# Expert tiles turned two ahead instead of one, with a ring of three banks for the first layer's output

### What is the reference?

```python
def _L0_ffn_ref(x, Wr, br, W1, b1, W2, b2):        # x: 4 x 1024 x 128, normalised
    scores = jnp.einsum('bsd,de->bse', x, Wr) + br
    _, topk_idx = jax.lax.top_k(scores, 2)
    ...                                            # weights: softmax over the two
    for i in range(8):
        xi = x * indicator[..., i:i + 1]
        h = jax.nn.relu(jnp.einsum('bsd,dh->bsh', xi, W1[i]) + b1[i])   # 128 -> 512
        yi = jnp.einsum('bsh,hd->bsd', h, W2[i]) + b2[i]                # 512 -> 128
        out = out + yi * weights[..., i:i + 1]
    return out

x = x + 0.5 * ffn(layernorm(x))
x = x + attention(layernorm(x))                    # 16 heads of 8
x = x + 0.5 * ffn(layernorm(x))
```

### What was edited?

The turned input gets three buffers and two PSUM banks (3 and 4), and each turn is made two tiles ahead. To free bank 3, the first layer's chunks go round banks 0 to 2, and TensorE waits until ScalarE has read the chunk three before.

```diff
+TSLOTS = 3
+HBANKS = 3
...
-        xst = carve([P, 2, ST])
+        xst = carve([P, TSLOTS, ST])
...  VectorE
-                    dve.tensor_copy(xst[:, N % 2, :], bank[4][:, 0:ST]).then_inc(xst_full, 1)
+                    dve.tensor_copy(xst[:, N % TSLOTS, :], bank[HBANKS + N % 2][:, 0:ST]).then_inc(xst_full, 1)
...
-                turned(0)
+                for n in range(TSLOTS - 1):
+                    turned(n)
                 for n in range(NST):
-                    if n + 1 < NST:
-                        turned(n + 1)
+                    if n + TSLOTS - 1 < NST:
+                        turned(n + TSLOTS - 1)
                     if n:
                         rows(n - 1)
...  ScalarE
-                        act.activation(hid[:, N % 2, c, :], bank[c][:, 0:ST], ACT.Relu,
+                        act.activation(hid[:, N % 2, c, :], bank[(N * HC + c) % HBANKS][:, 0:ST], ACT.Relu,
...  TensorE
                     pe.wait_ge(xs_in[N % XSLOTS], 16 * (N // XSLOTS + 1))
-                    if N:
-                        pe.wait_ge(xst_full, N)
+                    if N >= 2:
+                        pe.wait_ge(xst_full, N - 1)
+                    to = bank[HBANKS + N % 2]
                     for j in range(SUB):
-                        mm = pe.transpose(bank[4][:, j * P:(j + 1) * P], xs[:, N % XSLOTS, j, 0:D], ident[:, :])
+                        mm = pe.transpose(to[:, j * P:(j + 1) * P], xs[:, N % XSLOTS, j, 0:D], ident[:, :])
...
-                turn(0)
+                for n in range(TSLOTS - 1):
+                    turn(n)
                 for n in range(NST):
                     N = f * NST + n
-                    if n + 1 < NST:
-                        turn(n + 1)
+                    if n + TSLOTS - 1 < NST:
+                        turn(n + TSLOTS - 1)
                     pe.wait_ge(xst_full, N + 1)
                     pe.wait_ge(w_full, N + 1)
                     for c in range(HC):
-                        pe.matmul(bank[c][:, 0:ST], wbuf[:, N % 2, c * P:(c + 1) * P], xst[:, N % 2, :],
+                        k = N * HC + c
+                        if k >= HBANKS:
+                            pe.wait_ge(relu_done, k - HBANKS + 1)
+                        pe.matmul(bank[k % HBANKS][:, 0:ST], wbuf[:, N % 2, c * P:(c + 1) * P], xst[:, N % TSLOTS, :],
                                   start=True, stop=True).then_inc(h_full, 1)
```

### What does the profiler show before the change?

How to read it: one execution, slowest core, us unless ns; L and a number is a source line. 1 busy time by engine, 2 the same in 40 slices (tenths; PEclk the granted TensorE clock), 3 DMA queues, 4 the chain that set the end, 5 groups by cost and what they waited for, 6 DMA issues and landing times.

```text
span 972.9 us, 16478 instructions
## 1 busy us (share of the span) xinstructions
PE 802.4 (82%) x5445; PEld 420.8 (43%) x5445; DVE 472.4 (49%) x1769; ACT 736.4 (76%) x987; POOL 339.8 (35%) x405
## 2 busy tenths in 40 slices
PE   3319969998768877998788898999889879999992
PEld 3318858876522222222122221232212248888882
DVE  5776612266655565332645345433524357622353
ACT  0016748865379989999888999999999946888881
POOL 2572777735520121010110010200272143776552
PEclk9999979999989999999999999999999979999997
DMA  8321332322011000000000000005011011332424
GB/s 254 92 80 46 107 89 85 101 71 80 7 47 44 1 1 1 1 2 1 1 2 1 1 2 1 2 1 173 16 54 45 12 44 50 105 109 84 150 80 130
DMA packets 65017, 52.77 MB, mean 54 GB/s; under 512 B 7766, under 2 KB 58759, under 8 KB 64928
## 3 DMA queue, kind: packets, MB, share of 16 engines
q1 hardware_dynamic: 55840, 34.72, 12.9%
q0 software_dynamic: 9088, 16.94, 5.3%
HBM read 29.56 MB, written 23.90 MB: 55 GB/s over the span
## 4 chain that ended last, share of the span: by engine, by line
PE 51%; DVE 20%; ACT 17%; issue 9%; POOL 2%; DMA 1%; ACTq 0%; POOLq 0%; DVEq 0%; SPq 0%
ACT arena L1284 16%; PE psum L1330 12%; PE psum L1343 11%; PE psum L1429 11%; PE psum L1415 4%; PE psum L1362 2%; DVE XN L830 2%; PE psum L1391 2%; PE psum L1373 2%; PE psum L1309 2%; DVE stats L822 2%; PE psum L1318 1%; DVE oT L1011 1%; DVE X L964 1%; PE psum L1368 1%
## 5 line engine op out<-in xcount | busy, mean ns | idle before, releaser
L1284 ACT ACTIVATE arena<-psum 128x1024 f32<-128x1024 f32 x512 | 476.3, 1091 | 43.2 <-PE psum L1415 42.9
L1429 PE MATMUL psum<-arena,V 128*16 128x512 f32 x2048 | 275.6, 611 | 13.8 <-DVE oT L1011 13.2
L738 POOL DMA_INDIRECT sorted_x<-XN,dest x128 | 124.9, 976 | 169.2 <-DVE dest L892 131.8
L1257 ACT ACTIVATE arena<-psum,arena 128x256 f32<-128x256 f32 x312 | 138.4, 474 | 40.5 <-PE psum L1330 40.3
L1330 PE MATMUL psum<-arena 128*128 128x256 f32 x624 | 153.4, 390 | 1.7 <-ACT arena L1249 1.0
L1343 PE MATMUL psum<-arena 128*128 128x256 f32 x624 | 150.6, 385 | 0.0
L1415 PE MATMUL psum<-weights 32*128 32x512 f16 x1024 | 102.9, 392 | 39.3 <-ACT arena L1284 33.3
L746 POOL DMA_INDIRECT chosen_y<-own,y_at x108 | 105.8, 980 | 79.5 <-DVE own L988 54.7
L1330 PEld LDWEIGHTS psum<-arena 128*128 128x128 f32 x624 | 115.7, 196 | 16.4 <-DVE arena L981 2.4
L1343 PEld LDWEIGHTS psum<-arena 128*128 128x128 f32 x624 | 115.0, 194 | 13.9
L1415 PEld LDWEIGHTS psum<-weights 32*128 32x128 f16 x1024 | 26.0, 91 | 161.7 <-ACT arena L1284 129.2
(11 more groups left out here) (167 smaller groups left out, 763.6 us busy)
## 6 DMA issues: line engine op xcount, KB each, us to landing
xs<-sorted_x SPq DMA_DIRECT2D x78, 130.0 KB, 2.2
weights<-chosen_y SPq DMA_DIRECT2D x5, 1024.0 KB, 5.2
weights<-in_L_ffn_W_dram SPq DMA_DIRECT2D x2, 2048.0 KB, 9.0
weights<-in_L_ffn_W_dram SPq DMA_DIRECT2D x16, 256.0 KB, 6.4
sorted_x<-zeros SPq DMA_DIRECT2D x23, 130.0 KB, 2.9
sorted_x<-XN,dest POOLq DMA_INDIRECT x128, 2.3
weights<-chosen_y SPq DMA_DIRECT2D x1, 2048.0 KB, 8.4
chosen_y<-own,y_at POOLq DMA_INDIRECT x108, 2.3
```

What stands on the lines that cost most here:

```text
L738: pool.indirect_dma_start(xs_dram, bass.IndirectOffsetOnAxis(ap=dest[:, k, i:i + 1], axis=0), XN[:, i, :], None).then_inc(scattered[G.g], 16)
L1257: act.activation(hid[:, N % 2, c, :], bank[c][:, 0:ST], ACT.Relu, bias=wbuf[:, N % 2, B1_AT + c:B1_AT + c + 1]).then_inc(relu_done, 1)
L1284: act.activation(probs[:, u % PSLOTS, :], psum[:, at:at + 2, :].rearrange("p b n -> p (b n)"), ACT.Exp, scale=UNSCALE).then_inc(exp_done, 1)
L1429: mm = pe.matmul(bank[6][32 * j:32 * j + VW, :], V[:, b % 2, c, 4 * g + j, :], probs[:, u % PSLOTS, j % 2 * 512:(j % 2 + 1) * 512], start= ...
```

### How fast was the old version?

| | |
|---|---|
| median of 3 runs | 974.98 us (974.87 to 975.58) |
| profiled execution | 974.74 us, span 972.9 us, mean granted clock 0.969 |
| busy TensorE / ScalarE / VectorE / GpSimd | 82% / 76% / 49% / 35% |
| first layer, 624 matmul passes at L1330 | 153.4 us busy, 390 ns each |
| second layer, 624 passes at L1343 | 150.6 us busy, 385 ns each |
| first expert stage on TensorE | about 66.6 to 266 us of the span |
| second expert stage on TensorE | about 792.4 to 955.6 us of the span |

### What happened to the run time?

New time over old: 1.0065, so slower.

| | before | after |
|---|---|---|
| median | 974.98 us (974.87 to 975.58) | 981.71 us (979.25 to 984.46, 5 runs) |
| ratio after / before | | 1.0065, 95% interval 1.0042 to 1.0089 |
| profiled execution, span | 974.74 us, 972.9 us | 984.46 us, 982.5 us |
| mean granted clock of it | 0.969 | 0.960 |

The change made the kernel 0.65% slower (the ratio goes by all runs, not by the two medians, which are 6.7 us apart). The profiled execution of after is the slowest of its five, so its trace shows some time lost that the median does not have.

A forecast was written before the change was run, and what follows sets the result against it. TensorE was taken to bound the expert stages, at 3.89 us per warm tile. The sum 975.0 + 3.9 (one more tile) + 4.2 (ring) - 0.7 (copy waits) = 982.4 was taken as 981.8 us, range 977.8 to 985.5.

The forecast's parts named there:

- term of 4.2 us for the ring of three banks: Expert stages: fourth chunk's first matmul, held by the first chunk's ReLU, loses about 0.07 us in some 60 tiles.
- One more tile, 3.9 us, is left behind the landing of tile 13's rows.: First stage: TensorE meets the wait for tile 13's scattered rows before tile 11, leaving one more tile, 3.9 us, afterwards.
- the shift reaches the end: From the first stage on: GpSimd's backlog is gone long before the stage ends, so the 3.9 us should last.
- The first half of the step: Warm expert tile: first chunk's ReLU ends at 850.34, releases TensorE at 850.40; fourth chunk's 0.2 us load begins then.
- Of the 2.9 us of waits for VectorE's copies, 0.7 us is kept at the start of the second stage.: Three waits for turned tiles, 2.9 us: two lie before other waits that absorb them; about 0.7 us may be kept.
- The strongest other side: Scatter ends earlier relative to TensorE, ring free, deeper buffer saves 2.9 us whole: 972.1 us; chance of faster 0.04.

### Why was the prediction right, and where it was not?

The forecast was 981.8 us (977.8 to 985.5) and slower; measured were 981.71 us, a ratio of 1.0065. The direction and the main cause held. That the sum met the median so closely is luck: its term of 4.2 us for the ring of three banks measured nothing, and costs that it did not have filled the gap. Without that term it would have given 978.2 us.

**The main cause.** TensorE takes its instructions in order, and the change puts the turn of a tile, with its wait for that tile's rows, in front of one more tile's work. Where rows come early this costs nothing that the runs can tell. In the first stage the rows of tile 13 land only at about 135 to 137 us of the span, as GpSimd's scatter of the last group ends; TensorE stood before tile 12 for them before the change, and before tile 11 after it. That leaves one more tile, 3.9 us when warm, to be done after the same landing. With only the turns of tiles 12 to 14 put back, the kernel took 977.33 us, a ratio of 1.0013 instead of 1.0065: 0.0052 x 975 = 5.1 us of the loss. By the two intervals this is uncertain by some 2.4 us, so that the one tile of 3.9 us lies within it. With the deeper turns alone, without the ring, it took 984.14 us (1.0081), as slow as the whole change or slower. With the turns three ahead it took 1000.04 us (1.0257), where still more tiles waited behind late rows.

**"One more tile, 3.9 us, is left behind the landing of tile 13's rows."** Right. In the profiled execution the rows landed 2.05 us later and tile 13 started 5.87 us later, so the tile itself cost 3.8 us. That the shift reaches the end was right as well: it was 5.87 us at tile 13 and 5.91 us at tile 29.

**"The ring of three loses 0.07 us in each of some 60 tiles, 4.2 us."** Wrong, and the step that failed is that the weight load of the fourth chunk, 0.2 us long, must be over before its matmul begins. With the ring alone the kernel took 976.01 us beside 975.88 us, ratio 1.0001 (0.9992 to 1.0011), and a warm tile still took 3.90 us. The first half of the step was right. With the ring the load began 0.05 us after the end of the first chunk's ReLU, and 0.08 us later than it had stood before. But the matmul behind it kept its place, 0.216 us after the one before it, and so began 0.14 us after the start of its load. The 0.08 us were lost on the load alone. The rows read for the prediction had shown as much: there a warm tile's first load began at 849.13 us, and its matmul already at 849.23. The Trainium skill, page "TensorE: Matmul & The Clock Gate", section "Step-by-step: what each phase is for", says that TensorE may pull a weight load ahead of matmuls still in flight, while the matmuls keep their order. The trace agrees in that the late load, begun at 856.61, ran beside the matmul before its own, begun at 856.53. It did not pass the wait for the ReLU.

**"Of the 2.9 us of waits for VectorE's copies, 0.7 us is kept at the start of the second stage."** Wrong as to what is kept. The waits did fall, to 0.5 us, but nothing was kept there: from the first turn to the first layer of the second stage it took 2.83 us before (792.41 to 795.24) and 2.79 us after (801.16 to 803.95). The 1.3 us wait before tile 8 of the first stage went away too, and was absorbed by the wait for late rows two tiles on, as the prediction said of it.

**What the prediction did not have.** First, the second late input. Before tile 34 of the second stage TensorE now waits 1.30 us for the rows of tile 36. SyncE issues that load behind a fetch of finished rows that itself waits for GpSimd's sends, so the load does not come earlier when its user does. The prediction looked for late rows only where the trace before showed a wait, and this place had none: the load had slack, and the change used it up. It appears in the trace of each kernel that turned tile 36 two ahead, as a tile of 5.3 to 5.5 us instead of 3.9. Second, at the start of the first stage the turn of tile 2 moved from in front of tile 1 to in front of tile 0, where TensorE waits for ScalarE's copy of the weights or runs at the lower clock anyway. In tile 1 TensorE idled 1.3 to 1.4 us for VectorE instead of 0.4, and its granted clock then fell to 0.50 for some 3 us. In the traces that put tile 2 about 2 us back and, by way of the routing, the late rows too: GpSimd began its last group's scatter at 101.59 instead of 99.14 us. That the clock falls there because of the moved turn is likely, not shown, as the clock elsewhere stayed up behind longer idle times. With the first turns in their old places the trace lost both, but the time (982.82 us, ratio 1.0076) did not fall, so its share of the median stays open. Third, the profiled execution lost 1.7 us in tile 32 of the first stage, where the clock fell behind an idle time of 3.4 us that every trace has. It fell there in three of the eight traces (the whole change, the turns three ahead, the first turns put back) and not in the other five. Whether the change brings it on is open.

With the turns back in their old places at three spots (tiles 2 and 3 and tiles 12 to 14 of the first stage, tile 36 of the second) and everything else of the change left in, the kernel took 976.52 us beside 976.77 us, ratio 0.9999 (0.9984 to 1.0015). So the three spots together are the loss, within 0.15%. The turns of tiles 12 to 14 account for 0.52 of the 0.65%. The rest, 0.13% (0.03 to 0.22), is too near the noise to be divided between the other two.

The strongest other side, that the scatter would be early enough and the deeper buffer save its 2.9 us whole, did not come about: even with the turns back at the three spots the kernel was not faster than before. The wait before tile 8 of the first stage, the longest that the buffer removes, ends in front of the wait for late rows.

### What carries over to other kernels?

On an engine that works in order, running a producer step one tile further ahead also moves its wait one tile further ahead. Before doing so, list every input with the time it lands and the work that stands between its new wait and its old one; each late landing costs that work once, and slack that the trace does not show as a wait can be used up as well. Keep the distance where inputs are early, and fall back to the old place at the few tiles whose input is late: here six turns of 78 decided the result.

### What did the runs show of the hardware that was not expected?

- A weight load that waits, and a matmul that does not. With the ring of three banks the load of the fourth chunk waits for the ReLU of the first and begins 0.05 us after its end, 0.08 us later than without the wait. Its matmul begins 0.14 us after the start of the load, while the load's row is 0.19 us long, and keeps its distance of 0.216 us to the matmul before. This held in 75 of 78 tiles; in the other three, at the lower clock, the load was not late. The late release of the load cost TensorE nothing here.
- TensorE's granted clock after short idle times. In tile 1 of the first stage TensorE idled 0.44 us (before), 0.96 us (ring alone), 0.90 us (three spots back, and turns three ahead) and 1.18 us (first turns back), and the clock stayed at 1.00 (2.4 GHz). In the three traced kernels with the turns two ahead there, it idled 1.37, 1.36 and 1.33 us, and the next 2 us windows showed 0.71 to 0.79 and then 0.50. The second layer that followed took 3.14 to 3.58 us instead of 1.89. The length of the idle time does not decide it: behind 1.86 us in tile 2 of the second stage (1.85 or 1.86 in every trace), 2.66 us before tile 11 of the first with the turns back at three spots, and 1.37 us before tile 34 with the deeper turns alone, the next layer ran at full speed, and behind 3.4 us before tile 32 the clock fell in three traces of eight. The Trainium skill, page "TensorE: Matmul & The Clock Gate", section "What's actually happening", calls the throttled state the default, which "activity releases"; the rows agree in that each loss followed an idle time, and the window of 86 to 88 us of the whole change shows 1.00 again.
- The whole change spread over 979.25 to 984.46 us with mean granted clocks of 0.966 to 0.960, in the order of the times, while the kernel before had spread over 0.7 us in that session. Beside the experiments the kernel before spread too (974.5 to 977.31 and 974.52 to 979.96 us), so the wider spread is not shown to be the change's.
